# Local attention scores by four 64x64 quarters of TensorE's array, from an unpadded q

### Which function is being tuned?

```python
def local_attention(q, k, v):                       # q, k, v: (1, 8, 512, 64) on one core
    w = n // WINDOW                                 # WINDOW = 64
    bq = q.reshape(b, h, w, WINDOW, d) * 8.0
    bk, bv = look_around(k), look_around(v)         # (b, h, w, 128, d): window before, own window
    sim = einsum('bhwid,bhwjd->bhwij', bq, bk)
    mask = (i < j) | (i > j + WINDOW) | (j == -1)
    attn = softmax(where(mask, -max, sim), axis=-1)
    return einsum('bhwij,bhwjd->bhwid', attn, bv).reshape(b, h, n, d)
...
def _layer(x, ...):                                 # twice
    q, k, v = split(shift_token(x) @ wqkv, 3)
    q, k = rotary_xpos(l2norm(q) * qs, l2norm(k) * ksc)
    x = x + local_attention(q, k, v) @ wo
    h = layernorm(shift_token(x)) @ w1 + b1
    a, g = split(h, 2)
    return x + (a * gelu(g)) @ w2 + b2
```

### Which lines change?

The turned q is kept without padding, in one copy. A tile's scores, of both windows, are one task in two banks of a pair: bank `r` holds head `r` of each pair of heads, its partitions 0 to 63 the first window and 64 to 127 the second. After the two mask products, sixteen products of 64 features by 64 queries by up to 128 keys follow, in turn in the four quarters of the array. What was done window by window (`w`) behind it, maxima, exponentials, normalization and transposes, is done by head of the pair (`r`); an output product of a window then needs the transposes of both `r`. The fill with zeros ahead of the layers no longer covers q. The planner's estimates and dependences follow; its ranks stay.

```diff
@@ -172,7 +172,7 @@
 TILING = {"pv": "columns", "o": "columns", "h_turn": "whole", "gturn": "whole", "max": "whole", "st": "whole",
-          "s": "whole", "proj": "whole", "x_turn": "whole", "att_turn": "whole", "n2_turn": "whole", "qkT": "whole",
+          "s": "quads", "proj": "whole", "x_turn": "whole", "att_turn": "whole", "n2_turn": "whole", "qkT": "whole",
           "pT": "whole", "n_turn": "whole", "out_turn": "whole", "out_back": "whole"}
@@ -338,7 +338,7 @@
     p.rank = 0.05
-    p.add(("wipe",), "POOL", 2910, [("mir_sub",)])
+    p.add(("wipe",), "POOL", 1300, [("mir_sub",)])
 
@@ -543,26 +543,27 @@
                 add((scale_of(a), l, j), "DVE" if a else "POOL", 692 if a else 1010, [("turn", l, j, a), ("rnorm", l, j, a)])
-                add(("qkT", l, j, a), "PE", 430, [(scale_of(a), l, j)] + [tile_before("s", l, j, 2, w) for w in range(2)]
-                    + [tile_before("s", l, k, T, w) for w in range(2) for k in (j, min(j + 1, T - 1))],
-                    "one", ("qk_feat", l, j, a))
-                add(("qk_feat", l, j, a), "ACT", 620 if a else 1100, [("qkT", l, j, a), ("wipe",)])
+                add(("qkT", l, j, a), "PE", 430, [(scale_of(a), l, j), tile_before("s", l, j, 2)]
+                    + [tile_before("s", l, k, T) for k in (j, min(j + 1, T - 1))], "one", ("qk_feat", l, j, a))
+                add(("qk_feat", l, j, a), "ACT", 620, [("qkT", l, j, a)])
             add(("v", l, j), "PE", 870, [*shifted, tile_before("o", l, j, 2, 0), tile_before("o", l, j, 2, 1),
                                             tile_before("v_mix", l, j, 2)], "one", ("v_nat", l, j))
             add(("v_nat", l, j), "ACT", 600, [("v", l, j)])
             add(("v_mix", l, j), "SP", 1350, [("v_nat", l, j), tile_before("o", l, j, 1, 0), tile_before("o", l, j, 2, 0)], land=2300)
 
             step(0.25 + 0.1 * (j % 2))
+            add(("s", l, j), "PE", 1600, [("qk_feat", l, j, a) for a in range(2)] + ([("qk_feat", l, j - 1, 1)] if j else []),
+                "two", [("wexp", l, j, r) for r in range(2)])
+            for r in range(2):
+                add(("wmax", l, j, r), "DVE", 692, [("s", l, j)])
+                add(("wexp", l, j, r), "ACT", 1500, [("wmax", l, j, r), tile_before("pT", l, j, 1, r)], table="exp")
+                add(("wnorm", l, j, r), "DVE", 890, [("wexp", l, j, r)])
+                add(("pT", l, j, r), "PE", 430, [("wnorm", l, j, r)] + [tile_before("o", l, j, 2, w) for w in range(2)],
+                    "one", ("p_feat", l, j, r))
+                add(("p_feat", l, j, r), "ACT", 620, [("pT", l, j, r)])
             for w in range(2):
-                keys = [("qk_feat", l, j, a) for a in range(2)] + ([("qk_feat", l, j - 1, 1)] if j and not w else [])
-                add(("s", l, j, w), "PE", 1090, keys, "one", ("wexp", l, j, w))
-                add(("wmax", l, j, w), "DVE", 692, [("s", l, j, w)])
-                add(("wexp", l, j, w), "ACT", 1330, [("wmax", l, j, w), tile_before("pT", l, j, 1, w)], table="exp")
-                add(("wnorm", l, j, w), "DVE", 890, [("wexp", l, j, w)])
-                add(("pT", l, j, w), "PE", 430, [("wnorm", l, j, w), tile_before("o", l, j, 2, w)], "one", ("p_feat", l, j, w))
-                add(("p_feat", l, j, w), "ACT", 620, [("pT", l, j, w)])
                 values = [("v_nat", l, j)] if w else [("v_mix", l, j), ("v_mix", l, j - 1) if j else None]
-                add(("o", l, j, w), "PE", 625, [("p_feat", l, j, w)] + values, "one", ("o_f", l, j, w))
+                add(("o", l, j, w), "PE", 625, [("p_feat", l, j, r) for r in range(2)] + values, "one", ("o_f", l, j, w))
                 add(("o_f", l, j, w), "ACT", 400, [("o", l, j, w), tile_before("wo", l, j, 2)])
@@ -727,7 +728,7 @@
         ss, rn = sb("ss", [P, 2, 2 * NH]), sb("rn", [P, 2, 2 * NH])
-        q_t, k_t = sb("q_t", [P, 2, PAIRS, 2, P]), sb("k_t", [P, PAIRS, S])
+        q_t, k_t = sb("q_t", [P, 2, PAIRS, P]), sb("k_t", [P, PAIRS, S])
         v_nat, v_mix = sb("v_nat", [P, 2, NH, DH]), sb("v_mix", [P, 2, NH, DH])
@@ -769,7 +770,7 @@
                       "clear": [(gb[:, :, :, :].bitcast(F32), 0.0), (ahead[:, 0:1], 0.0), (ahead[:, P + 1:], 0.0)],
-                      "wipe": [(q_t[:, :, :, :, :], 0.0), (h_t[64:P, 0:1], 0.0), (v_mix[:, :, :, :], 0.0)]}
+                      "wipe": [(v_mix[:, 1, :, :], 0.0), (h_t[64:P, 0:1], 0.0), (v_mix[:, 0, :, :], 0.0)]}
 
@@ -912,32 +913,37 @@
                     elif kind == "s":
-                        l, j, w = ix
-                        q0 = j * P + 64 * w
-                        k0 = max(q0 - 64, 0)
+                        l, j = ix
+                        for r in range(2):
+                            mm(z[:, r, :].rearrange("p (c k) -> p c k", c=PAIRS), identb[:, :],
+                               mask[:, int(j == 0), :].unsqueeze(1).broadcast_to([P, PAIRS, P]), True, False)
                         for a in range(2):
                             pe.wait_ge(*upto("qk_feat", l, j, a))
-                        if j and not w:
+                        if j:
                             pe.wait_ge(*upto("qk_feat", l, j - 1, 1))
-                        mm(z.rearrange("p (c k) -> p c k", c=PAIRS), identb[:, :],
-                           mask[:, int(q0 == 0), :].unsqueeze(1).broadcast_to([P, PAIRS, P]), True, False)
                         for c in range(PAIRS):
-                            m = mm(z[:, c * P + k0 - q0 + 64:(c + 1) * P], q_t[:, j % 2, c, w, :], k_t[:, c, k0:q0 + 64],
-                                   False, c == PAIRS - 1)
+                            for r in range(2):
+                                rr = slice(DH * r, DH * r + DH)
+                                for w in range(2):
+                                    q0 = j * P + 64 * w
+                                    k0 = max(q0 - 64, 0)
+                                    m = mm(z[64 * w:64 * w + 64, r, c * P + k0 - q0 + 64:(c + 1) * P],
+                                           q_t[rr, j % 2, c, 64 * w:64 * w + 64], k_t[rr, c, k0:q0 + 64], False, c == PAIRS - 1)
                     elif kind == "pT":
-                        l, j, w = ix
-                        pe.wait_ge(*upto("wnorm", l, j, w))
+                        l, j, r = ix
+                        pe.wait_ge(*upto("wnorm", l, j, r))
                         for c in range(PAIRS):
-                            m = turn(z[:, c * P:(c + 1) * P], wexp[:, w * PAIRS + c, :])
+                            m = turn(z[:, c * P:(c + 1) * P], wexp[:, r * PAIRS + c, :])
                     elif kind == "o":
                         l, j, w = ix
-                        pe.wait_ge(*upto("p_feat", l, j, w))
+                        for r in range(2):
+                            pe.wait_ge(*upto("p_feat", l, j, r))
                         for values in [("v_nat", l, j)] if w else [("v_mix", l, k) for k in range(max(j - 1, 0), j + 1)]:
                             pe.wait_ge(*upto(*values))
                         for c in range(PAIRS):
                             for r in range(2):
                                 m = mm(z[64 * r:64 * r + 64, c * 64:(c + 1) * 64], (v_nat if w else v_mix)[:, j % 2, 2 * c + r, :],
-                                       p_t[:, j % 2, w * PAIRS + c, 64 * r:64 * r + 64])
+                                       p_t[:, j % 2, r * PAIRS + c, 64 * w:64 * w + 64])
                     elif kind == "wo":
@@ -1068,14 +1074,8 @@
                         act.wait_ge(*upto("qkT", l, j, a))
-                        act.wait_ge(*upto("wipe"))
-                        z = bank("qkT", l, j, a)
-                        if a:
-                            m = A(k_t[:, :, j * P:(j + 1) * P], z.rearrange("p (c n) -> p c n", c=PAIRS), ACT.Copy)
-                        else:
-                            for r in range(2):
-                                rr = slice(DH * r, DH * r + DH)
-                                m = A(q_t[rr, j % 2, :, :, rr], z[rr, :].rearrange("p (c w n) -> p c w n", c=PAIRS, w=2), ACT.Copy)
+                        m = A(k_t[:, :, j * P:(j + 1) * P] if a else q_t[:, j % 2, :, :],
+                              bank("qkT", l, j, a).rearrange("p (c n) -> p c n", c=PAIRS), ACT.Copy)
                     elif kind == "v_nat":
@@ -1084,21 +1084,21 @@
                     elif kind == "wexp":
-                        l, j, w = ix
-                        act.wait_ge(*upto("wmax", l, j, w))
+                        l, j, r = ix
+                        act.wait_ge(*upto("wmax", l, j, r))
                         i = l * T + j - 1
                         if i >= 0:
-                            act.wait_ge(*upto("pT", i // T, i % T, w))
-                        z = bank("s", l, j, w)
+                            act.wait_ge(*upto("pT", i // T, i % T, r))
+                        z = bank("s", l, j)[:, r, :]
                         for c in range(PAIRS):
-                            k = w * PAIRS + c
+                            k = r * PAIRS + c
```

(24 more changed lines are left out.)

### What did one profiled run look like?

How to read it: one execution, slowest core, us unless ns; L and a number is a source line. 1 busy time by engine, 2 the same in 40 slices (tenths; PEclk the granted TensorE clock), 3 DMA queues, 4 the chain that set the end, 5 groups by cost and what they waited for, 6 DMA issues and landing times. The chain is left out here.

```text
span 212.0 us, 6332 instructions; the slowest of 8 cores (208.1 to 212.0 us)
## 1 busy us (share of the span) xinstructions
PE 193.8 (91%) x2325; PEld 146.9 (69%) x2325; DVE 164.4 (78%) x357; ACT 151.7 (72%) x404; POOL 108.9 (51%) x189
## 2 busy tenths in 40 slices
PE   7497999869999999998999998999999999998991
PEld 2262557648676889688688676668669866877991
DVE  4857999772998774492786888899988799986494
ACT  2145677826777778768796978698878989698840
POOL 4639750100371355296784678753687039733362
PEclk9669999979999999999999999999999999999999
DMA  4987845874000000020000022000120001201001
GB/s 108 136 227 168 169 116 112 246 235 165 9 3 3 3 3 3 0 53 3 2 3 5 4 48 49 1 3 0 26 53 2 2 16 36 51 5 25 3 9 43
DMA packets 9050, 11.37 MB, mean 54 GB/s; under 512 B 1550, under 2 KB 6200, under 8 KB 9020
## 3 DMA queue, kind: packets, MB, share of 16 engines
q1 hardware_dynamic: 8588, 10.75, 21.1%
q10 hardware_dynamic: 432, 0.21, 0.4%
HBM read 7.29 MB, written 1.84 MB: 43 GB/s over the span
## 5 line engine op out<-in xcount | busy, mean ns | idle before, releaser
L1247 DVE TENSOR_REDUCE gm<-pair 128x2 f32<-128x1024 f32 x32 | 37.5, 1214 | 4.7 <-PE pair L781 4.4
L781 PE MATMUL pair<-vt,probs 128*64 128x65 f32 x1024 | 36.8, 226 | 2.4 <-issue 2.4
L781 PEld LDWEIGHTS pair<-vt,probs 128*64 128x64 f32 x1024 | 32.7, 139 | 8.7 <-issue 5.1
L977 ACT ACTIVATE probs<-pair 128x1024 f32<-128x1024 f32 x32 | 32.5, 1025 | 6.0 <-PE pair L781 5.9
L1386 POOL TENSOR_TENSOR rn<-rn,neg_half 128x8 f32<-128x8 f32 x16 | 27.9, 1746 | 1.3
L977 ACT ACTIVATE wexp<-pair,wm 128x128 f32<-128x128 f32 x64 | 22.7, 377 | 4.1 <-DVE wm L1317 3.9
L781 PE MATMUL pair<-wqkv,h_t 128*128 128x512 f32 x48 | 24.0, 609 | 0.4 <-ACT h_t L977 0.2
L1132 DVE TENSOR_TENSOR work<-pair,rot 128x512 f32<-128x512 f32 x32 | 21.2, 680 | 0.0
L781 PE MATMUL pair<-q_stack,k_stack 128*128 128x128 bf16 x256 | 19.3, 222 | 0.3 <-issue 0.2
L781 PE MATMUL pair<-k_stack,q_stack 128*128 128x512 bf16 x64 | 18.1, 396 | 0.6 <-ACT k_stack L977 0.4
L1467 POOL CAST gb<-gm 128x4 bf16<-128x4 f32 x16 | 3.3, 207 | 29.7 <-DVE gm L1247 29.6
(11 more groups left out here) (165 smaller groups left out, 427.1 us busy)
## 6 DMA issues: line engine op xcount, KB each, us to landing
v_mix<-v_nat SPq DMA_DIRECT2D x14, 128.0 KB, 2.3
wqkv<-in_wqkv SPq DMA_DIRECT2D x2, 768.0 KB, 9.0
spread<-in_spread SPq DMA_DIRECT2D x2, 384.0 KB, 9.0
parts_scratch<-shared SPq DMA_DIRECT2D x2, 384.0 KB, 5.1
w<-in_w SPq DMA_DIRECT2D x2, 341.0 KB, 8.5
parts_scratch<-shared SPq DMA_DIRECT2D x2, 256.0 KB, 5.3
work<-in_tables SPq DMA_DIRECT2D x1, 512.0 KB, 5.2
wo<-in_wo SPq DMA_DIRECT2D x2, 256.0 KB, 7.2
```

The costliest lines, as they stand in the source:

```text
L781: return pe.matmul(b_out, lhsT, rhs, start=start, stop=stop, skip_group_check=True)
L977: return act.activation(dst, src, fn, **kw)
L1247: m = dve.tensor_reduce(gm[:, i % STEP_BUFFERS, s % 2, :], bank("max", s, k), AX, ALU.max, negate=True)
```

### What were the times without the change?

| quantity | value |
| --- | --- |
| separately timed runs | 213.44, 216.13, 216.83 us (median 216.13) |
| span of the profiled execution | 212.0 us, slowest of 8 cores (208.1 to 212.0) |
| TensorE products, weight loads | 193.8 us (91%), 146.9 us (69%) |
| VectorE | 164.4 us (78%) |
| ScalarE | 151.7 us (72%) |
| GpSimd | 108.9 us (51%) |

### What was predicted before the run?

In the attention layers TensorE was taken as nearly always busy, within a mixed chain of waits. From 216.1 us, 5 us saved and 1 us given back made 212.1 us, range 206.5 to 218.0.

### Did it help?

Slower: a run takes 14.0% more time than it did.

The changed kernel takes 245.19 us (median of 4 runs, 243.08 to 246.08); the kernel before took 215.06 us beside it (median of 4). The ratio is 1.1398, 95% interval 1.1313 to 1.1483: 30 us slower.

A forecast was written before the change was run, and what follows sets the result against it.

The forecast's parts named there:

- The step that failed: Attention layers: later maxima and outputs, paired banks and a shifted planned order on every engine give back 1 us.
- The strongest way to the other side: Attention layers: late bank release and shuffled order idle TensorE 1 us a tile, quarters don't overlap: about 224 us; slower 0.17.
- What the change saves: Attention layers: of TensorE's 4.0 us and about 1 us for the shorter path and ScalarE, 5 us off.
- The sum: Whole kernel: 216.1 us, less 5 us saved, plus 1 us given back, makes 212.1 us.
- the term: Score products on TensorE: from 1.05 to about 0.55 us a tile, 4.0 us less over eight tiles.
- Whether the quarters overlap: Score products: if four quarters overlap as two halves do, sixteen cost 0.034 us each, about 0.55 us a tile.
- A reading of the chain of waits: Attention layers: TensorE's products and transposes hold 17.1 and 3.7% of a mixed chain, so savings don't shorten one for one.

### Why was the prediction wrong?

The prediction was 212.1 us, 4 us faster; the kernel took 245.2 us, 30 us slower, far outside the range and on the other side.

- **The main cause is the order of tasks.** The planner makes each engine's list from estimates, dependences and a table of ranks. The change gave it new estimates and a joint score task, and left the ranks; it made another order, in which TensorE comes to tasks whose inputs are late. In one gap the transpose of a tile waited 4.39 us for a reciprocal root that GpSimd's list had behind 4.6 us of work for the next layer, though the root's own input lay ready 5.9 us before it started; in another a transpose of the first block waited 4.54 us for products on GpSimd and sums on VectorE. With the changed kernel's products and waits kept and only the planner's ranks replaced by the old order's places, the time was 216.9 us: 28.3 us of the loss are the order. The other way round, the kernel before with one estimate changed (480 ns less for the copy of q), and nothing else, took 244.4 us in its one run. The planner deals out PSUM banks along with the order, so each of these runs changed both; but the run at 216.9 us had 149 of 311 tasks in other banks than the kernel before, the changed kernel 158, so that having other banks does not by itself make the loss. Which of the change's new inputs made the order wasn't tried.
- **The step that failed** was to give back about 1 us for the joint waits, the paired banks and a planned order that "shifts on every engine". It was one line in the text, priced without any row. The strongest way to the other side, 1 us of waiting in each of eight tiles for 224 us, named shuffled order as a source but sized it far too small: TensorE's idle time from 105 us on rose from 9.0 to 31.2 us. By the runs the order costs 28.3 us and the joint waits and banks 7.1 us, where both together had stood at 1 us.
- **The gaps cost twice.** The span grew by 32.3 us. TensorE's idle time in it rose by 24.0 us and its busy time by 8.3 us, from 193.8 to 202.1 us, though the scores take less; the same products in the old order were busy 189.0 us. Behind both gaps of over 4 us the granted clock was 0.50 (1.2 GHz): after the gap of 4.39 us eight transposes took 1.91 us, where they had taken 1.04 us ahead of it. By the Trainium skill, page "TensorE: Matmul & The Clock Gate", section "Part 1: The HAM clock gate", the low level is where the engine stands by default and activity lifts it to full speed; the trace agrees, with 0.50 granted after the gap and 1.00 over the stretch before the change.
- **The joint score task was mis-sized as well, by less.** It was put into the same 1 us. With the old products and nearly the old order, the joint task with its waits and its banks cost 7.1 us (222.0 against 214.9 us), as TensorE's idle time (16.0 against 9.0 us) at the same busy time; the few tasks that still stood in another order are in that price. The trace shows where the waiting grew: ahead of the first output products, which wait for both transposes, from 0.3 to 3.3 us, and ahead of the transposes, which follow the maxima, from 0.5 to 2.3 us. Which part of the task does it wasn't tried.
- **What the change saves met its forecast by luck.** The sum put it at 5 us, and in the old order the quarters and the single copy were worth 5.1 us together (216.9 us with them, 222.0 us with the old products and the padded q). But the sum counted eight whole products and sixteen quarters a tile at the time of one record of the trace, 0.132 and 0.034 us, and an f32 product leaves two records. By its own prices a tile's scores go from 2.1 to 1.1 us, so the term was 8 us and not 4. The runs come near that: 0.125 and 0.037 us a record, 2.0 and 1.2 us a tile, 6.5 us over eight tiles. Of these, 5.2 us show in TensorE's whole busy time, and together with the copy 5.1 us in the time: a term of half its size met a gain that is passed on in part. How the 5.1 us divide between products and copy wasn't tried. In the new order they were worth nothing that could be measured: 245.2 us with them and 245.3 us with the old products, at 31.2 and 31.4 us of TensorE's idle time.
- **Whether the quarters overlap** was open in the sum, and they do. By the Trainium skill, page "TensorEngine Tiling (Array Packing)", section "Key Properties", different tiles of the array can load weights and multiply in parallel; the trace agrees, as a record of a 64x64 product of 128 columns, 0.27 us from start to end, adds 0.037 us, where one of a whole product, as long from start to end, adds 0.125 us.
- **A reading of the chain of waits was off.** The forecast took the shares 17.1 and 3.7% as TensorE's part of the chain from 105 us on. They are shares of the whole stretch; the chain reaches back only to 134.17 us, and TensorE's two lines hold 22.3 of its 75.8 us, 29%. That the chain is mixed holds all the same.

Step by step, the kernel before took 214.9 us, with the joint task in nearly the old order 222.0 us (+7.1), with quarters and single copy 216.9 us (-5.1), and with the planner's new order 245.2 us (+28.3). These steps add up to the whole by their making, and another sequence of them divides it otherwise: in the new order the quarters and the copy give nothing.

### What carries over to other kernels?

Where a program or a table of tuned ranks fixes the order of tasks, any edit to what it reads is a change of the order, and that has to be priced before the edit's own savings: here an estimate alone moved the time by 14%. The planner's own length, the end of its last task by its estimates, gave the sign without a run: 196.0 us for the kernel before, 216.3 us for the changed one, 216.5 us with the one estimate changed and 201.7 us with the changed tasks in the old order, where the runs gave 214.9, 245.2, 244.4 and 216.9 us. Compare the lists of tasks before and after, and time a new piece of work in the old order; then its worth (here 5 us), the price of its new waits (7 us) and the price of the order (28 us) can be told apart. And count the records that one product leaves in the trace before a group's mean is taken as the price of a product. In this kernel, where TensorE stood at 9 tenths in most slices, the gaps also brought the clock down.

### What did the runs show of the hardware that was not expected?

A 64x64 product in one of four quarters, f32 and 128 columns, adds 0.037 us of TensorE's busy time a record at a granted clock of 0.98. A record of a whole product of 512 columns takes 0.50 us there (19.1 us for 38), so 128 columns one after another would take 0.126 us, and 0.063 us with two products at a time: more than two quarters run at once. In the changed kernel the mean clock from 105 us on was 0.89; behind both gaps of over 4 us it was 0.50, and the same transposes took 1.8 times as long (1.91 against 1.04 us).
